# Issuing the products of V and of yT in turn, matmul by matmul, in a graph attention kernel

## The chip, the core and the metric

The kernel runs on one core of one Trainium2 chip. The core has five engines that run side by side and meet only through semaphores: TensorE (PE) multiplies, VectorE (DVE), ScalarE (ACT) and GpSimd (POOL) work element by element, and SyncE (SP) starts the transfers. The metric is the device time of one execution, in microseconds (us). Lower is better.

## The reference

For each of 128 graphs with 128 nodes of 512 features (`x`) and an adjacency matrix `adj`:

```python
output = feature @ weight
q, k = feature @ wq, feature @ wk
alpha = q @ k.T                       # 128 x 128 for each graph
alpha = maximum(alpha, 0) * (graph != 0)
alpha = softmax(alpha, axis=1)
x = layernorm(x + alpha @ output)
```

Everything is float32.

## The kernel before

The kernel takes the graphs in 64 pairs. It forms M = wq wkT once, then for each pair yT = M-product of xT, and V, which holds x times the weights and, in the same matmuls, the raw attention scores alpha. Each float32 operand is split into a high and a low part (`_hi`, `_lo`), and a product of two operands takes three matmuls for each of two chunks of 128, so six matmuls: high by high, high by low, low by high (`product`, L315). The splitting is work of the other engines: ACT makes the high part, DVE or POOL the low part.

Both V and yT are computed with a Strassen-like scheme: seven block products, in the order A11, S2, S1, S3, A12, A22, S4 (`PRODUCTS`), with sums of blocks between them. A product of yT (`y_product`) is six matmuls with 256 moving columns. A product of V (`v_product`) is six matmuls with 384 moving columns for A11, A12, A22 and S1 (they read `wy_hi`, `wy_lo`) and with 256 for S2, S3 and S4 (they read `wr_hi`, `wr_lo`). The products go to six accumulator banks: `v_a`, `v_b`, `v_c` for V and `y_a`, `y_b`, `y_c` for yT.

A *half* (`half(r, k)`) is the unit of the loop. It computes V of pair q = 4r + k and yT of pair q + 2, in turn product by product: A11 of V, A11 of yT, S2 of V, S2 of yT, and so on. Between A12 and A22 it runs `attend`, six matmuls of 512 columns for the pair before. So a half has 90 matmuls. Where k is even (slot 0) this text calls it an even half, otherwise an odd half. `half` runs 60 times: twice for round 0, four times for each of the rounds 1 to 14 (13 of them in the loop), twice in the last round. What comes before it (`first_step`, `first_half`) and after it (`last_pairs`) is written out.

The order on each engine is written out by hand. Semaphores tie them: `v_done` and `y_done` count products (the last matmul of a product raises them), and TensorE waits for what DVE, ACT and POOL make. The names that matter here:

- `v_c21`, L1043 on DVE: adds the A22 product of V. It opens the stretch of DVE that is followed below. `alpha_added`, `masked_done` follow it.
- `y_c21`, then `y_d_second` (L1084, odd halves): the A22 product of yT and a difference of blocks. ACT then makes `y_hi_d_c21` (L736), DVE `y_lo_d_c21` (L1040, raises `y_dc21_lo`), then DVE the low part of a block of x (L1040, `xo_lo`).
- At the head of the next half DVE runs `row_max` (L1148), `y_c12_add` (raises `y_c12`; it adds the S4 product of the half before and so frees bank `y_c`), `v_u2_add` and `y_u2_add`.
- Before the S1 product of V TensorE waits for `v_c12`, `y_lo_done` and `y_dc21_lo`; before the S1 product of yT for `y_c12`.

Of the kernel before, what the change touches and what calls it, by code (L numbers as in the profile page):

```python
# [13 lines left out]
P = 128  # L14
BANK = 512
HALF = 256
# [6 lines left out]
A11, A12, A22, S1, S2, S3, S4 = range(7)  # L23
# [7 lines left out]
FIRST = 2  # L31
# [4 lines left out]
def graph_attention_layernorm(nc, xt, x, adjt, w, wqt, wkt, out):  # L36
# [10 lines left out]
    with ctx:  # L47
# [7 lines left out]
        m_hi, m_lo = sb("m_hi", [P, 7, 2, HALF], F32R), sb("m_lo", [P, 7, 2, HALF], F32R)  # L55

        minus_half = sb("minus_half", [P, 2])
        wy_hi, wy_lo = sb("wy_hi", [P, 4, 2, BANK], F32R), sb("wy_lo", [P, 4, 2, BANK], F32R)
        wr_hi, wr_lo = sb("wr_hi", [P, 3, 2, HALF], F32R), sb("wr_lo", [P, 3, 2, HALF], F32R)
# [24 lines left out]
        xo_hi = [xo_hi0, sb("xo_hi1", [P, 7, 2, HALF], F32R)]  # L84
        xo_lo = [xo_lo0, sb("xo_lo1", [P, 7, 2, HALF], F32R)]
# [18 lines left out]
        v_a, v_b, v_c, y_a, y_b, y_c = bank[0:6]  # L104
# [30 lines left out]
        def v_cols(t, s):  # L135
            return t[:, P:P + HALF] if s == 0 else t[:, 0:HALF]
# [12 lines left out]
        def both_slots(t):  # L149
# [10 lines left out]
        m_done, y_done, v_done, attn_done = sem("m_done"), sem("y_done"), sem("v_done"), sem("attn_done")  # L160
# [3 lines left out]
        m_copied, m_hi_done, m_split = sem("m_copied"), sem("m_hi_done"), sem("m_split")  # L164
# [4 lines left out]
        first_v_done, first_v_hi, first_v_lo = sem("first_v_done"), sem("first_v_hi"), sem("first_v_lo")  # L169
        mt_done = sem("mt_done")  # L170
        wt_done, w_hi_done, wt_hi_done = sem("wt_done"), sem("w_hi_done"), sem("wt_hi_done")
        w_split, wt_split = sem("w_split"), sem("wt_split")

        x_hi_done = [sem(f"x_hi_done{s}") for s in range(2)]
        y_s1, y_c11_hi, y_c11_copied, y_hi_done = sem("y_s1"), sem("y_c11_hi"), sem("y_c11_copied"), sem("y_hi_done")
        v_s1, v_c11_hi, v_rest_hi, alpha_copied = sem("v_s1"), sem("v_c11_hi"), sem("v_rest_hi"), sem("alpha_copied")
        exp_done, p_hi_done, squared, normalised = sem("exp_done"), sem("p_hi_done"), sem("squared"), sem("normalised")

        x_lo_a = [sem(f"x_lo_a{s}") for s in range(2)]
        y_u2, y_u3, y_c22, y_c21, y_c12, y_c11_lo = (  # L180
            sem("y_u2"), sem("y_u3"), sem("y_c22"), sem("y_c21"), sem("y_c12"), sem("y_c11_lo"))
        v_u2, v_u3, v_c22, v_c21, v_c12, v_c11_lo, v_rest_lo = (
            sem("v_u2"), sem("v_u3"), sem("v_c22"), sem("v_c21"), sem("v_c12"), sem("v_c11_lo"), sem("v_rest_lo"))
        y_d_second, y_dc21_lo = sem("y_d_second"), sem("y_dc21_lo")
# [29 lines left out]
        def there(r, k):  # L214

            return not isinstance(r, int) or 0 <= 4 * r + k < pairs
# [97 lines left out]
        def _(pe):  # L314
# [9 lines left out]
            def y_product(k, j, s, to, opens=False):  # L324
                cols = slice(j * P, (j + 1) * P)
                return product(to[:, 0:HALF], (m_hi[:, k, :, cols], m_lo[:, k, :, cols]),
                               (xo_hi[s][:, k, :, :], xo_lo[s][:, k, :, :]), opens).then_inc(y_done, 1)

            def v_product(k, slot, s, to, opens=False):
                nodes_of = slice(slot * P, (slot + 1) * P)  # L330
                left = xo_hi[s][:, k, :, nodes_of], xo_lo[s][:, k, :, nodes_of]
                if k in (A11, A12, A22, S1):
                    cols = slice(slot * P, slot * P + HALF + P)
                    to, right = to[:, 0:HALF + P], (wy_hi[:, k, :, cols], wy_lo[:, k, :, cols])
                else:
                    to, right = v_cols(to, slot), (wr_hi[:, k - S2, :, :], wr_lo[:, k - S2, :, :])
                return product(to, left, right, opens).then_inc(v_done, 1)
# [36 lines left out]
            def first_half(k):  # L374
# [57 lines left out]
                y(S4, y_c, 0)  # L432
                whole_v(A22, A12, slot, v_b[:, right], False)

            def half(r, k):

                q = r * 4 + k
                u = q + 2
                n, m = q - FIRST, u - FIRST
                slot, j = k % 2, k % 2  # L440
                group = r * 2 + k // 2 - 1
                next_group = group + 1
                s, s_next = k // 2 % 2, (k // 2 + 1) % 2
                has_v, has_y = there(r, k), there(r, k + 2)
                after_v = seven(r, k - 1)

                if has_v:

                    pe.wait_ge(y_c11_lo, n - slot + 2)
                    if slot == 1:  # L450
                        pe.wait_ge(y_lo_done, group * 3 + 2)
                    if after_v:
                        pe.wait_ge(v_c11_lo, n)
                    else:
                        pe.wait_ge(first_v_lo, 3 * FIRST - 1)
                        pe.wait_ge(m_split, M_PARTS)
                    v_product(A11, slot, s, v_a, opens=True)
                if has_y:
                    if j == 0:
                        pe.wait_ge(x_lo_a[1], next_group * 2 + 1)  # L460
                    pe.wait_ge(y_c11_lo, m)
                    y_product(A11, j, s_next, y_a, opens=True)
                if has_v:
                    if after_v:
                        pe.wait_ge(v_c21, n)
                        pe.wait_ge(alpha_added, n)
                    else:
                        pe.wait_ge(first_v_lo, 3 * FIRST)
                        pe.wait_ge(wt_split, 1)
                    v_product(S2, slot, s, v_b, opens=True)  # L470
                if has_y:
                    if j == 0:
                        pe.wait_ge(x_lo_s[1], next_group * 2 + 1)
                    pe.wait_ge(y_c21, m)
                    y_product(S2, j, s_next, y_b, opens=True)
                if has_v:
                    if after_v:
                        pe.wait_ge(v_c12, n)
                    else:
                        pe.wait_ge(wt_split, 2)  # L480
                    if slot == 0:
                        pe.wait_ge(y_lo_done, group * 3 + 1)
                    pe.wait_ge(y_dc21_lo, group + 1)
                    v_product(S1, slot, s, v_c, opens=True)
                if has_y:
                    pe.wait_ge(y_c12, m)
                    y_product(S1, j, s_next, y_c, opens=True)
                if has_v:
                    pe.wait_ge(v_u2, n + 1)
                    v_product(S3, slot, s, v_b)  # L490
                if has_y:
                    pe.wait_ge(y_u2, m + 1)
                    y_product(S3, j, s_next, y_b)
                if has_v:
                    pe.wait_ge(v_s1, n + 1)
                    pe.wait_ge(y_lo_done, group * 3 + 3)
                    v_product(A12, slot, s, v_a)
                if has_y:
                    if j == 0:
                        pe.wait_ge(x_lo_a[1], next_group * 2 + 2)  # L500
                    pe.wait_ge(y_s1, m + 1)
                    y_product(A12, j, s_next, y_a)
                if there(r, k - 1):
                    attend(r, k - 1)
                if has_v:
                    if not after_v:
                        pe.wait_ge(wt_split, 3)
                    pe.wait_ge(v_u3, n + 1)
                    v_product(A22, slot, s, v_b)
                if has_y:  # L510
                    pe.wait_ge(y_u3, m + 1)
                    y_product(A22, j, s_next, y_b)
                if has_v:
                    if not after_v:
                        pe.wait_ge(w_split, W_PARTS)
                    pe.wait_ge(v_c22, n + 1)
                    v_product(S4, slot, s, v_c)
                if has_y:
                    if j == 0:
                        pe.wait_ge(x_lo_s[1], next_group * 2 + 2)  # L520
                    pe.wait_ge(y_c22, m + 1)
                    y_product(S4, j, s_next, y_c)

            def attend(r, k):
                q = r * 4 + k
                s = k % 2
                pe.wait_ge(p_lo_done, q + 1)
                if seven(r, k):
                    pe.wait_ge(v_c11_lo, q - FIRST + 1)
                    pe.wait_ge(v_rest_lo, q - FIRST + 1)  # L530
                else:
                    pe.wait_ge(first_v_lo, 3 * (q + 1))
                if there(r, k - 1):
                    pe.wait_ge(residual_done, q * 2)
                for b in range(2):
                    cols = slice(b * d, (b + 1) * d)
                    terms = [(p_hi, v_hi[s]), (p_hi, v_lo[s]), (p_lo, v_hi[s])]
                    for n, (p, v) in enumerate(terms):
                        last = nc.tensor.matmul(attended[b], p[:, b, :], v[:, cols], start=n == 0, stop=n == 2)  # L539
                    last.then_inc(attn_done, 1)  # L540
# [1144 lines left out]
```

## Time and profile before

| | us |
|---|---|
| median of 3 runs | 839.82 (839.54 to 840.02) |
| profiled execution | 839.07 |
| its span, first to last instruction | 837.3 |

| engine | busy us | share of the span |
|---|---|---|
| PE (matmul) | 828.3 | 99% |
| PEld (weight load) | 805.0 | 96% |
| DVE | 719.7 | 86% |
| ACT | 622.7 | 74% |
| POOL | 641.3 | 77% |

Matmuls are pipelined: each starts before the one ahead of it has ended, so the duration of a row (0.28 us for 256 columns) is longer than the distance between two starts (0.12 us). Distances between starts tell the pace. The mean granted clock of TensorE was 0.998 of full speed.

### The profile page before, as it was taken

The numbers are of one execution on the slowest core, as the hardware profiler recorded it, in microseconds if no ns is written. First come the engines' busy times: TensorE is split into PE (matmuls) and PEld (weight loads), VectorE is DVE, ScalarE is ACT, GpSimd is POOL, SyncE is SP. The second block draws the span as 40 slices with busy tenths as digits, with TensorE's granted clock in tenths as the row PEclk, the third lists the DMA queues.
The fourth block names the chain that finished last, engine by engine and source line by source line (L and its number), as shares of the span: only waits on it lengthen the run. The fifth ranks groups of instructions, "written<-read, shape, count | busy, mean of one in ns | idle before, by whom it ended". The sixth has DMA issues, their size and how long they took to land.

```text
span 837.3 us, 19933 instructions
## 1 busy us (share of the span) xinstructions
PE 828.3 (99%) x5815; PEld 805.0 (96%) x5815; DVE 719.7 (86%) x1811; ACT 622.7 (74%) x1634; POOL 641.3 (77%) x700
## 2 busy tenths in 40 slices
PE   9999999999999999999999999999999999999996
PEld 6999999999999999999999999999999999999995
DVE  6988888988888888888888888888889888889877
ACT  5577777777777777877777777777777777777775
POOL 2798787778778788778788788787788787788543
PEclk9999999999999999999999999999999999999999
DMA  8134443344344344343334343344343344343233
GB/s 296 47 97 154 141 139 132 124 130 153 131 145 132 113 138 157 116 159 132 113 134 160 113 162 128 117 132 163 113 157 118 132 132 151 125 154 118 89 120 127
DMA packets 55017, 112.78 MB, mean 135 GB/s; under 512 B 4304, under 2 KB 12752, under 8 KB 54992
## 3 DMA queue, kind: packets, MB, share of 16 engines
q1 hardware_dynamic: 54560, 111.69, 40.3%
q10 hardware_dynamic: 432, 0.79, 0.3%
q8 instruction: 12, 0.20, 0.1%
q14 instruction: 13, 0.11, 0.0%
HBM read 78.91 MB, written 33.55 MB: 134 GB/s over the span
## 4 chain that ended last, share of the span: by engine, by line
PE 99%; DVE 0%; POOL 0%; POOLq 0%; issue 0%; DVEq 0%; ACT 0%
PE banks L320 87%; PE banks L539 10%; PE banks L620 1%; PE banks L618 1%; DVE x_in L1392 0%; POOLq L47 0%; POOL rstd L1529 0%; PE banks L549 0%; DVE x_in L1463 0%; DVEq L47 0%; DVE v_lo L1040 0%; ACT v_hi L1026 0%; DVE zeros L1298 0%; POOL offset L1531 0%; DVE neg_mean L1444 0%
## 5 line engine op out<-in xcount | busy, mean ns | idle before, releaser
L320 PE MATMUL banks<-xo_hi,m_hi 128*128 128x256 f32 (+1 forms) x884 | 249.4, 282 | 0.0
L320 PE MATMUL banks<-xo_lo,m_hi 128*128 128x256 f32 (+1 forms) x884 | 248.9, 282 | 0.0
L320 PE MATMUL banks<-xo_hi,m_lo 128*128 128x256 f32 (+1 forms) x884 | 248.4, 281 | 0.0
L320 PE MATMUL banks<-wy_hi,xo_hi 128*128 128x384 f32 (+1 forms) x532 | 178.0, 335 | 0.0
L320 PE MATMUL banks<-wy_hi,xo_lo 128*128 128x384 f32 (+1 forms) x532 | 177.3, 333 | 0.0
L320 PE MATMUL banks<-wy_lo,xo_hi 128*128 128x384 f32 (+1 forms) x532 | 177.0, 333 | 0.0
L1470 POOL TENSOR_TENSOR xo_lo<-raw,xo_hi 128x768 fp32r<-128x768 f32 (+1 forms) x122 | 170.4, 1398 | 0.0
L320 PEld LDWEIGHTS banks<-xo_lo,m_hi 128*128 128x128 f32 x884 | 166.4, 188 | 0.8
L320 PEld LDWEIGHTS banks<-xo_hi,m_lo 128*128 128x128 f32 x884 | 166.1, 188 | 0.7
L320 PEld LDWEIGHTS banks<-xo_hi,m_hi 128*128 128x128 f32 x884 | 165.7, 187 | 1.1
L1043 DVE TENSOR_TENSOR vt<-banks,vt 128x256 f32<-128x256 f32 x305 | 127.3, 417 | 30.8 <-PE banks L320 27.9
L1043 DVE TENSOR_TENSOR yt<-banks,yt 128x256 f32<-128x256 f32 x310 | 129.5, 418 | 25.4 <-ACT yt L708 15.3
L1470 POOL TENSOR_TENSOR wy_lo<-yt,wy_hi 128x384 fp32r<-128x384 f32 (+2 forms) x93 | 101.8, 1095 | 58.5 <-ACT wy_hi L723 32.8
L1529 POOL TENSOR_TENSOR rstd<-var_eps,minus_half 128x2 f32<-128x2 f32 x63 | 45.3, 719 | 91.6 <-DVE var_eps L1183 88.2
L1040 DVE TENSOR_TENSOR xo_lo<-raw,xo_hi 128x256 fp32r<-128x256 f32 (+1 forms) x126 | 113.8, 905 | 0.3 <-ACT xo_hi L856 0.2
L802 ACT ACTIVATE x_in<-x_in,offset,rstd 128x512 f32<-128x512 f32 x122 | 92.9, 809 | 24.9 <-POOL offset L1531 24.9
L320 PE MATMUL banks<-wr_hi,xo_lo 128*128 128x256 f32 x370 | 104.2, 282 | 0.0
L320 PE MATMUL banks<-wr_hi,xo_hi 128*128 128x256 f32 x370 | 104.0, 281 | 0.0
L320 PE MATMUL banks<-wr_lo,xo_hi 128*128 128x256 f32 x370 | 103.9, 281 | 0.0
L320 PEld LDWEIGHTS banks<-wy_hi,xo_hi 128*128 128x128 f32 x532 | 99.9, 188 | 2.4
L320 PEld LDWEIGHTS banks<-wy_lo,xo_hi 128*128 128x128 f32 x532 | 99.9, 188 | 2.4
L320 PEld LDWEIGHTS banks<-wy_hi,xo_lo 128*128 128x128 f32 x532 | 99.9, 188 | 0.0
(164 smaller groups left out, 1896.4 us busy)
## 6 DMA issues: line engine op xcount, KB each, us to landing
x_in<-in_x SPq DMA_DIRECT2D x64, 512.0 KB, 4.0
raw<-in_xt SPq DMA_DIRECT2D x62, 512.0 KB, 3.3
out_y<-x_in SPq DMA_DIRECT2D x62, 512.0 KB, 3.0
adj_in<-in_adjt SPq DMA_DIRECT2D x64, 128.0 KB, 2.2
wqt_raw<-in_wqt SPq DMA_DIRECT2D x4, 256.0 KB, 5.2
w_raw<-in_w SPq DMA_DIRECT2D x2, 512.0 KB, 7.4
out_y<-x_in SPq DMA_DIRECT2D x3, 256.0 KB, 2.3
wkt_raw<-in_wkt ACTq DMA_DIRECT2D x2, 256.0 KB, 4.3
```

The lines of the kernel that those rows point to most:

```text
L320: last = nc.tensor.matmul(to, lt[:, c, :], rt[:, c, :], start=opens and c == n == 0, stop=c == 1 and n == 2, skip_group_check=not opens)
L539: last = nc.tensor.matmul(attended[b], p[:, b, :], v[:, cols], start=n == 0, stop=n == 2)
L618: nc.tensor.matmul(bank[2], zeros[:, 0:P], zeros[:, :], start=True, stop=True)
L620: return nc.tensor.matmul(m_bank[i], a[:, o, i * P:(i + 1) * P], b[:, o, :], start=first, stop=last)
L802: last = nc.scalar.activation(x_in[s][:, b, :], x_in[s][:, b, :], ACT.Identity, bias=offset[t][:, b:b + 1], scale=rstd[t][:, b:b + 1])
L1040: return nc.vector.tensor_tensor(lo, whole, hi.bitcast(F32), ALU.subtract)
L1043: return nc.vector.tensor_tensor(to, one, other, ALU.add)
L1470: return nc.gpsimd.tensor_tensor(lo, whole, hi.bitcast(F32), ALU.subtract)
L1529: nc.gpsimd.tensor_tensor(rstd[t][:, :], var_eps[t][:, :], minus_half[:, :], ALU.pow).then_inc(rstd_done, 1)
```

## The change

In the loop each pair of products is issued by one function, `both`, which alternates: a matmul of V, a matmul of yT, and so on, twelve in all. The waits of both products stand ahead of the first matmul, and the last two matmuls raise `v_done` and `y_done`. The arithmetic, the operands, the banks and the order within a product are the same. The code ahead of the loop and behind it, and the other engines, are the same.

```diff
+            def both(k, slot, s, v_to, s_next, y_to, opens=False):
...
+                for c in range(2):
+                    for n, (a, b) in enumerate([(0, 0), (0, 1), (1, 0)]):
+                        first, last = opens and c == n == 0, c == 1 and n == 2
+                        of_v = nc.tensor.matmul(v_to, v_left[a][:, c, :], v_right[b][:, c, :], start=first, stop=last,
+                                                skip_group_check=not opens)
+                        of_y = nc.tensor.matmul(y_to, y_left[a][:, c, :], y_right[b][:, c, :], start=first, stop=last,
+                                                skip_group_check=not opens)
+                of_v.then_inc(v_done, 1)
+                of_y.then_inc(y_done, 1)
...
-                if has_v:
-                    if after_v:
-                        pe.wait_ge(v_c12, n)
-                    else:
-                        pe.wait_ge(wt_split, 2)
-                    if slot == 0:
-                        pe.wait_ge(y_lo_done, group * 3 + 1)
-                    pe.wait_ge(y_dc21_lo, group + 1)
-                    v_product(S1, slot, s, v_c, opens=True)
-                if has_y:
-                    pe.wait_ge(y_c12, m)
-                    y_product(S1, j, s_next, y_c, opens=True)
...
+                if after_v:
+                    pe.wait_ge(v_c12, n)
+                else:
+                    pe.wait_ge(wt_split, 2)
+                if slot == 0:
+                    pe.wait_ge(y_lo_done, group * 3 + 1)
+                pe.wait_ge(y_dc21_lo, group + 1)
+                pe.wait_ge(y_c12, m)
+                both(S1, slot, s, v_c, s_next, y_c, opens=True)
```

The other six products are changed in the same way.

The first place is TensorE at the S1 products of an even half in the loop. The 384-column matmuls are those of V, the ones with `m_hi` or `m_lo` those of yT. Before:

```order
L482 ISA [waits v_c12]
L320 MATMUL banks<-wy_hi,xo_hi0 128x384 [waits y_dc21_lo,y_lo_done]
L320 MATMUL banks<-wy_lo,xo_hi0 128x384
L320 MATMUL banks<-wy_hi,xo_lo0 128x384
L320 MATMUL banks<-wy_hi,xo_hi0 128x384
L320 MATMUL banks<-wy_lo,xo_hi0 128x384
L320 MATMUL banks<-wy_hi,xo_lo0 128x384
L320 MATMUL banks<-xo_hi1,m_hi 128x256 [waits y_c12]
L320 MATMUL banks<-xo_lo1,m_hi 128x256
```

And of the changed kernel, the same place:

```order
L496 ISA [waits v_c12]
L450 MATMUL banks<-wy_hi,xo_hi0 128x384 [waits y_c12,y_dc21_lo,y_lo_done]
L452 MATMUL banks<-xo_hi1,m_hi 128x256
L450 MATMUL banks<-wy_lo,xo_hi0 128x384
L452 MATMUL banks<-xo_lo1,m_hi 128x256
L450 MATMUL banks<-wy_hi,xo_lo0 128x384
L452 MATMUL banks<-xo_hi1,m_lo 128x256
```

The wait for `y_c12` has moved from the seventh matmul to the first.

The second place is TensorE at the A22 products, behind `attend` (`v_hi`, `p_lo`). Before:

```order
L539 MATMUL banks<-v_hi1,p_lo 128x512
L320 MATMUL banks<-wy_hi,xo_hi0 128x384 [waits v_u3]
L320 MATMUL banks<-wy_lo,xo_hi0 128x384
L320 MATMUL banks<-wy_hi,xo_lo0 128x384
L320 MATMUL banks<-wy_hi,xo_hi0 128x384
L320 MATMUL banks<-wy_lo,xo_hi0 128x384
L320 MATMUL banks<-wy_hi,xo_lo0 128x384
L320 MATMUL banks<-xo_hi1,m_hi 128x256 [waits y_u3]
```

And of the changed kernel, from the first matmul of A22 to its last:

```order
L450 MATMUL banks<-wy_hi,xo_hi0 128x384 [waits y_u3,v_u3]
L452 MATMUL banks<-xo_hi1,m_hi 128x256
L450 MATMUL banks<-wy_lo,xo_hi0 128x384
L452 MATMUL banks<-xo_lo1,m_hi 128x256
L450 MATMUL banks<-wy_hi,xo_lo0 128x384
L452 MATMUL banks<-xo_hi1,m_lo 128x256
L450 MATMUL banks<-wy_hi,xo_hi0 128x384
L452 MATMUL banks<-xo_hi1,m_hi 128x256
L450 MATMUL banks<-wy_lo,xo_hi0 128x384
L452 MATMUL banks<-xo_lo1,m_hi 128x256
L450 MATMUL banks<-wy_hi,xo_lo0 128x384
L452 MATMUL banks<-xo_hi1,m_lo 128x256
```

The last matmul of V, which raises `v_done`, was the sixth of the twelve and is now the eleventh. The last of yT is the twelfth in both.

## Rows read from the trace of the kernel before

**Rows 1.** The page: busy time by engine, and the chain that ended last.
```profile
PE 828.3 (99%) x5815; PEld 805.0 (96%) x5815; DVE 719.7 (86%) x1811; ACT 622.7 (74%) x1634; POOL 641.3 (77%) x700
...
PE 99%; DVE 0%; POOL 0%; POOLq 0%; issue 0%; DVEq 0%; ACT 0%
```
**Rows 2.** Waits of TensorE: engine, line, releaser: us in total, times, longest.
```profile
PE banks L618 <- DVE zeros L1298: 1.2, 1, 1.2
```
**Rows 3.** Timeline, TensorE: start, duration, instruction; A22 (odd half) to S3 (even half).
```profile
403.92 0.33 PE L320 MATMUL banks<-wy_hi,xo_hi 128*128 128x384 f32 x1
...
404.80 0.34 PE L320 MATMUL banks<-wy_hi,xo_lo 128*128 128x384 f32 x1
404.97 0.28 PE L320 MATMUL banks<-xo_hi,m_hi 128*128 128x256 f32 x1
...
405.69 0.28 PE L320 MATMUL banks<-wr_hi,xo_hi 128*128 128x256 f32 x1
...
410.26 0.34 PE L320 MATMUL banks<-wy_hi,xo_hi 128*128 128x384 f32 x1
...
411.31 0.28 PE L320 MATMUL banks<-xo_hi,m_hi 128*128 128x256 f32 x1
...
411.89 0.28 PE L320 MATMUL banks<-xo_hi,m_lo 128*128 128x256 f32 x1
412.01 0.28 PE L320 MATMUL banks<-wr_hi,xo_hi 128*128 128x256 f32 x1
```
**Rows 4.** Timeline, DVE, the same stretch.
```profile
405.20 0.42 DVE L1043 TENSOR_TENSOR vt<-banks,vt 128x256 f32<-128x256 f32 x1
...
407.72 1.02 DVE L1040 TENSOR_TENSOR wy_lo<-yt,wy_hi 128x512 fp32r<-128x512 f32 x1 [0.35 <-ACT wy_hi L736]
...
410.14 0.41 DVE L1043 TENSOR_TENSOR yt<-banks,yt 128x256 f32<-128x256 f32 x1
...
411.39 0.42 DVE L1043 TENSOR_TENSOR yt<-banks,yt 128x256 f32<-128x256 f32 x1 [0.51 <-ACT yt L708]
```
**Rows 5.** Timeline, DVE and TensorE: the last of the 29 even halves.
```profile
789.01 0.41 DVE L1043 TENSOR_TENSOR yt<-banks,yt 128x256 f32<-128x256 f32 x1
789.06 0.34 PE L320 MATMUL banks<-wy_hi,xo_hi 128*128 128x384 f32 x1
```
**Rows 6.** Timeline, DVE and TensorE: the first of them.
```profile
81.71 0.41 DVE L1043 TENSOR_TENSOR yt<-banks,yt 128x256 f32<-128x256 f32 x1
81.83 0.34 PE L320 MATMUL banks<-wy_hi,xo_hi 128*128 128x384 f32 x1
```
**Rows 7.** Timeline, DVE and TensorE: the one late S1 of yT.
```profile
132.87 0.41 DVE L1043 TENSOR_TENSOR yt<-banks,yt 128x256 f32<-128x256 f32 x1
133.38 0.34 PE L320 MATMUL banks<-xo_hi,m_hi 128*128 128x256 f32 x1
133.56 0.28 PE L320 MATMUL banks<-xo_lo,m_hi 128*128 128x256 f32 x1
```
**Rows 8.** Timeline, TensorE and DVE: a DVE instruction that waited for A22 of V.
```profile
126.87 0.34 PE L320 MATMUL banks<-wy_hi,xo_lo 128*128 128x384 f32 x1
127.25 0.42 DVE L1043 TENSOR_TENSOR vt<-banks,vt 128x256 f32<-128x256 f32 x1 [0.18 <-PE banks L320]
```
**Rows 9.** Timeline, an odd half: ACT's copy of alpha, DVE's y_c12, TensorE's S1 of V.
```profile
424.13 0.27 ACT L765 COPY alpha_part<-banks 128x128 f32<-128x128 f32 x1 [0.80 <-PE banks L320]
...
421.09 0.41 DVE L1043 TENSOR_TENSOR yt<-banks,yt 128x256 f32<-128x256 f32 x1
422.89 0.34 PE L320 MATMUL banks<-wy_hi,xo_hi 128*128 128x384 f32 x1
```
**Rows 10.** Timeline, TensorE: 20 matmuls that change bank each time, then 24 that hardly do.
```profile
6.89 1.08 PE L620 MATMUL banks<-wk_hi,wq_lo 128*128 128x512 f32 x4
...
11.45 0.61 PE L620 MATMUL banks<-wk_hi,wq_hi 128*128 128x512 f32 x2
...
16.89 0.39 PE L320 MATMUL banks<-xo_hi,m_hi 128*128 128x512 f32 x1
```

More of the change, by code:

```diff
@@ L433, in first_half @@
                 whole_v(A22, A12, slot, v_b[:, right], False)
+            def both(k, slot, s, v_to, s_next, y_to, opens=False):
+                nodes_of, cols = slice(slot * P, (slot + 1) * P), slice(slot * P, (slot + 1) * P)
+                v_left = xo_hi[s][:, k, :, nodes_of], xo_lo[s][:, k, :, nodes_of]
+                if k in (A11, A12, A22, S1):
+                    wide = slice(slot * P, slot * P + HALF + P)
+                    v_to, v_right = v_to[:, 0:HALF + P], (wy_hi[:, k, :, wide], wy_lo[:, k, :, wide])
+                else:
+                    v_to, v_right = v_cols(v_to, slot), (wr_hi[:, k - S2, :, :], wr_lo[:, k - S2, :, :])
+                y_to = y_to[:, 0:HALF]
+                y_left = m_hi[:, k, :, cols], m_lo[:, k, :, cols]
+                y_right = xo_hi[s_next][:, k, :, :], xo_lo[s_next][:, k, :, :]
+                for c in range(2):
[7 more added lines that the diff above has]
+                of_y.then_inc(y_done, 1)
             def half(r, k):
@@ L443, in half @@
                 s, s_next = k // 2 % 2, (k // 2 + 1) % 2
-                has_v, has_y = there(r, k), there(r, k + 2)
                 after_v = seven(r, k - 1)
-                if has_v:
-                    pe.wait_ge(y_c11_lo, n - slot + 2)
-                    if slot == 1:
-                        pe.wait_ge(y_lo_done, group * 3 + 2)
-                    if after_v:
-                        pe.wait_ge(v_c11_lo, n)
-                    else:
-                        pe.wait_ge(first_v_lo, 3 * FIRST - 1)
-                        pe.wait_ge(m_split, M_PARTS)
-                    v_product(A11, slot, s, v_a, opens=True)
@@ L458, in half @@
-                if has_y:
[L459 to L477, printed above, removed]
-                        pe.wait_ge(v_c12, n)
-                    else:
-                        pe.wait_ge(wt_split, 2)
-                    if slot == 0:
-                        pe.wait_ge(y_lo_done, group * 3 + 1)
-                    pe.wait_ge(y_dc21_lo, group + 1)
-                    v_product(S1, slot, s, v_c, opens=True)
@@ L485, in half @@
-                if has_y:
-                    pe.wait_ge(y_c12, m)
-                    y_product(S1, j, s_next, y_c, opens=True)
[L488 to L522, printed above, removed]
+                pe.wait_ge(y_c11_lo, n - slot + 2)
@@ new lines, in half @@
+                if slot == 1:
+                    pe.wait_ge(y_lo_done, group * 3 + 2)
+                if after_v:
+                    pe.wait_ge(v_c11_lo, n)
+                else:
+                    pe.wait_ge(first_v_lo, 3 * FIRST - 1)
+                    pe.wait_ge(m_split, M_PARTS)
+                if j == 0:
+                    pe.wait_ge(x_lo_a[1], next_group * 2 + 1)
+                pe.wait_ge(y_c11_lo, m)
+                both(A11, slot, s, v_a, s_next, y_a, opens=True)
+                if after_v:
+                    pe.wait_ge(v_c21, n)
+                    pe.wait_ge(alpha_added, n)
+                else:
+                    pe.wait_ge(first_v_lo, 3 * FIRST)
+                    pe.wait_ge(wt_split, 1)
@@ new lines, in half @@
+                if j == 0:
+                    pe.wait_ge(x_lo_s[1], next_group * 2 + 1)
+                pe.wait_ge(y_c21, m)
+                both(S2, slot, s, v_b, s_next, y_b, opens=True)
+                if after_v:
+                    pe.wait_ge(v_c12, n)
+                else:
+                    pe.wait_ge(wt_split, 2)
[3 more added lines that the diff above has]
+                pe.wait_ge(y_c12, m)
@@ new lines, in half @@
+                both(S1, slot, s, v_c, s_next, y_c, opens=True)
+                pe.wait_ge(v_u2, n + 1)
+                pe.wait_ge(y_u2, m + 1)
+                both(S3, slot, s, v_b, s_next, y_b)
+                pe.wait_ge(v_s1, n + 1)
+                pe.wait_ge(y_lo_done, group * 3 + 3)
+                if j == 0:
+                    pe.wait_ge(x_lo_a[1], next_group * 2 + 2)
+                pe.wait_ge(y_s1, m + 1)
+                both(A12, slot, s, v_a, s_next, y_a)
+                attend(r, k - 1)
@@ new lines, in half @@
+                if not after_v:
+                    pe.wait_ge(wt_split, 3)
+                pe.wait_ge(v_u3, n + 1)
+                pe.wait_ge(y_u3, m + 1)
+                both(A22, slot, s, v_b, s_next, y_b)
+                if not after_v:
+                    pe.wait_ge(w_split, W_PARTS)
+                pe.wait_ge(v_c22, n + 1)
+                if j == 0:
+                    pe.wait_ge(x_lo_s[1], next_group * 2 + 2)
+                pe.wait_ge(y_c22, m + 1)
+                both(S4, slot, s, v_c, s_next, y_c)
```

## The prediction

> **What bounds the kernel now.** Read the page first: TensorE is busy 99% of the span, and the chain that ended last lies on it for 99% [rows 1]. Then the waits, of TensorE alone: its one listed wait is the start of the program [rows 2]. So in the loop nothing is ever late for TensorE by enough to be listed, and the time is the number of matmuls by their pace. Such a kernel gains only from fewer or faster matmuls, and loses by anything that comes late. The change removes no matmul. What must be read next is how close to late the other engines are, and that the waits view can't tell: it shows idle time, not margin. The timelines of TensorE and DVE, laid beside each other over one even half, show it. DVE's `y_c12_add` ends at 410.14 + 0.41 = 410.55 [rows 4]. The S1 product of V starts at 410.26, the S1 product of yT, the one that waits for `y_c12`, at 411.31 [rows 3]. The margin is there only because six matmuls of V stand ahead.
>
> **The change, part by part.**
>
> *Pace of the matmuls.* Same count, same columns. New is that every matmul goes to another bank than the one before it. Within a product the distances are (404.80 - 403.92) / 5 = 0.176 us for 384 columns and (411.89 - 411.31) / 5 = 0.116 for 256. At the change from V to yT the distance is 404.97 - 404.80 = 0.17, from yT to V 412.01 - 411.89 = 0.12 [rows 3]. A pair of both is 0.292 within products and 0.29 at the changes. `both` has five more such pairs than before, in 7 products of 60 halves: 2100. At 0.002 each that is 4 us less, with the rows' step of 0.01 no better than a bound. The other bound is at the start of the program, where 20 matmuls of 512 columns that go round four banks take 11.45 - 6.89 = 4.56, 0.228 each, and 24 that mostly stay in one take 16.89 - 11.45 = 5.44, 0.2267 each [rows 10]. Changing would cost 0.0013 by that, in (84 - 14) x 60 = 4200 places 5.5 us. I take -1, nearer the row from the loop itself.
>
> *The merged wait at S1 of an even half.* The first matmul of V now waits for `y_c12` too. In this half it would start at 410.26, and `y_c12` is there at 410.55: 0.29 late. The same 0.29 stands in the first such half (81.71 + 0.41 against 81.83 [rows 6]), and 0.36 in the last (789.01 + 0.41 against 789.06 [rows 5]), 29 in all. The 30th, the first even half of `half`, follows code that isn't changed and isn't counted.
>
> *Waking TensorE.* How soon it goes on is shown at one place: there `y_c12` ended at 132.87 + 0.41 = 133.28, the first matmul behind it is recorded at 133.38, and the next comes 0.18 later where 0.12 is usual [rows 7]. So the first really ran from 133.56 - 0.12 = 133.44, 0.16 after the add had ended. That is 0.16 more.
>
> *The products of V end later.* The last matmul of A22 of V starts at 404.80 now. As the eleventh of twelve it starts at 405.69 - 0.12 - 0.17 = 405.40 [rows 3]. DVE gets it 0.38 after that start (127.25 against 126.87, a place where it waited for nothing else [rows 8]), at 405.78. Now it begins `v_c21` at 405.20 [rows 4]. From there to `y_c12` DVE works in a fixed order, `v_c21`, alpha and its mask, `y_c21`, the difference, `v_c12`, the low parts, the row maximum, with 0.35 us of idle time that waits for ACT, which itself waits for the difference. There is nothing in it to take up a delay: 5.35 us from 405.20 to 410.55. So `y_c12` moves by 405.78 - 405.20 = 0.58. A second path gives about the same: in an odd half ACT's copy of alpha is idle 0.80 us and waits for S1 of V [rows 9], whose last matmul also moves by 0.6; the masks' exponent, `p_hi`, DVE's `p_lo` and all that DVE does up to `v_c21` stand behind it. The two are in parallel, not a sum.
>
> *Sum.* 0.29 + 0.16 + 0.58 = 1.03 us in each of 29 halves, 29.9 us. In one even half the chain was longer, S1 of yT itself was late there [rows 7]: V of S1 started 1.05 before 133.38, and the add ended 0.95 after that, 0.66 more than 0.29. With it 30.5, with the pace 29.5. Bounds of a stall: 0.45 if none of the delay arrived, and 1.2 if both paths of the delay were to add part of their 0.58.
>
> *What doesn't wait.* Odd halves: `y_c12` ends at 421.50, S1 of V starts at 422.89 [rows 9], a margin of 1.39 against 0.74. S3 of the same even half: `y_u2` ends at 411.39 + 0.42 = 411.81 [rows 4], 412.39 with the delay, usable at 412.55. S1 began at 410.26 + 1.03 and lasts 1.75 (410.26 to 412.01), so S3 is due at 413.04. It would wait if S1 didn't. The products due behind the stall are later by 1.03 and what they need by less, so the stall isn't passed on twice. It does not heal either: the next odd half ends its A22 of V relative to the matmuls as late as this one.
>
> The profiled execution took 839.07, its span 837.3. 839.07 + 29.5 = 868.6. The median of the runs is 0.75 above the profiled one, so about 869.
>
> **A rule against the row.** From 256 to 512 columns a matmul grows from 0.116 to 0.228 us [rows 3, 10], 0.112 for 256 columns, so 0.004 of a matmul of 256 is not columns. That is the most that another order could take away, and rows 3 show no more than 0.001 of it at a change of bank.
> The Trainium skill, "TensorE: Matmul & The Clock Gate", section Back-to-back issue gap, gives the isolated warm gap as the columns over 2.4 GHz plus 2.5 ns, so 0.1625 us for 384 and 0.1092 for 256. By it a pair of this kernel carries 0.020 us that is no part of the pace, and if staying in one bank were the cause, some 40 us would go, and the time would be an estimated 830. The changes of bank in rows 3 speak against that reading.
>
> **The rivals.**
> 1. *The delay is absorbed.* Only the late wait itself shows: DVE would have to make up 0.58 us between A22 and `y_c12`. For it: 0.35 us of idle time in the stretch. Against: it is ACT's answer to DVE's own result. 29 x 0.45 + 0.66 - 1 = 12.7, so 852.5.
> 2. *More comes late.* The delay reaches ACT and POOL too, and DVE has to wait for them a second time within the stretch, or S3 or A22 waits as well. A second piece of idle time like the 0.35 of rows 4 in each of the 29 is 10.2 us: 879. Against: ACT and POOL have their work from the same delayed results and had time left.
> 3. *Not slower: `y_c12` is there in time.* S1 of V in even halves waits only if `y_c12` comes less than 0.16 us before it. It would have to come 1.03 us earlier than worked out. For it: that a merged wait is only as late as its latest part, and TensorE had no waits [rows 2]. Against: 29 halves with the add ended after the start. It leaves the pace alone: 839.8 - 1 = 839.
> 4. *A stream of alternating matmuls is faster than one change of bank shows.* At most the 0.004 of above in each of 84 x 60 = 5040 matmuls, 20 us. Between A22 of an odd half and S1 of the next (4.86 of two halves) DVE and not TensorE sets the time, so some four fifths of it count, 16: 870 - 16 = 854, still slower. Only with a gain beyond what the rows leave, and the stalls smaller as well, does it come out ahead of before.
>
> **How the numbers follow.** Forecast, stalls of about 1.03 in 29 even halves: 0.72, with a range of its own of 864 to 876 (0.95 to 1.1 for a stall, most of -4 to +5.5 for the pace). Rival 1: 0.10. Rival 2: 0.09. Rival 3: 0.05. Rival 4: 0.04. The range for 8 in 10 covers the forecast and reaches to rival 1 on one side and to rival 2 on the other: 852 to 878. A change within 0.2% (1.7 us) is what a measurement of this kernel can't tell from none. Slower by more than that: 0.72 + 0.10 + 0.09, and rival 4 but for 0.01, 0.94. Within: 0.03 of rival 3. Faster by more: the other 0.02 of rival 3, where the pace gains its 4 us, and 0.01 of rival 4, 0.03.
>
> **What would show it.** In the profile after: a new row in the waits of TensorE, some 29 times, released by DVE's add into `yt` (L1043), about 0.9 to 1.1 us each and some 30 in all; TensorE's share of the span down from 99% to about 95%; even halves longer by about 1.03 us, odd halves as long as now; the distance from the start of A22 of V to DVE's `v_c21` up from 1.28 (403.92 to 405.20) to about 1.86; twelve matmuls of a 384 and 256 pair in 1.75 us. Even halves with stalls of 0.45 would prove rival 1, waits in odd halves or before S3 rival 2, no waits rival 3, and twelve matmuls in clearly under 1.75 us rival 4. The prediction fails if `y_c12` isn't what ends the wait, or if the distances between matmuls move by over 0.002 us.

## The result, and the profile after

| | before | after |
|---|---|---|
| median, us | 839.68 (839.02 to 840.02, 6 runs) | 871.24 (871.06 to 871.88, 6 runs) |
| profiled execution, us | 839.07 | 871.06 |
| its span, us | 837.3 | 869.3 |

The ratio is 1.0379, 95% interval 1.0368 to 1.0390: the change makes the kernel 31.6 us slower, where 29.5 were forecast. The profiled runs differ by 32.0 in span.

Busy time and the chain that ended last, from the page of the changed kernel (before: [rows 1]):

```profile
PE 835.2 (96%) x5815; PEld 805.6 (93%) x5815; DVE 714.3 (82%) x1811; ACT 627.8 (72%) x1634; POOL 636.7 (73%) x700
...
PE 59%; DVE 26%; issue 10%; ACT 4%; DVEq 1%; POOL 0%; POOLq 0%; ACTq 0%
```

The chain, which lay on TensorE for 99%, now lies on it for 59% and runs over DVE for 26% and ACT for 4%.

The waits of TensorE and of its weight loads (engine, line, releaser: us in total, times, longest; before: [rows 2]):

```profile
PE banks L450 <- DVE yt L1042: 25.1, 29, 1.0
...
PEld banks L450 <- issue: 30.1, 29, 1.1
```

29 times the first matmul of `both` waits for DVE's add into `yt`. The matmul row says 25.1 us, the weight load's 30.1. A wait holds the load as well as the matmul, and the idle time is counted from the modelled end of the matmul before, so both rows are short of what was lost. The distance between starts tells it. One such place, by the timeline (start, duration, instruction; first TensorE and its weight load, then DVE):

```profile
417.99 0.34 PE L450 MATMUL banks<-wy_hi,xo_hi 128*128 128x384 f32 x1
...
419.45 0.34 PE L450 MATMUL banks<-wy_hi,xo_lo 128*128 128x384 f32 x1
...
424.19 0.27 PE L452 MATMUL banks<-xo_hi,m_lo 128*128 128x256 f32 x1
425.34 0.41 PE L450 MATMUL banks<-wy_hi,xo_hi 128*128 128x384 f32 x1 [0.88 <-DVE yt L1042]
425.59 0.28 PE L452 MATMUL banks<-xo_hi,m_hi 128*128 128x256 f32 x1
...
425.31 0.19 PEld L450 LDWEIGHTS banks<-wy_hi,xo_hi 128*128 128x128 f32 x1 [1.05 <-issue]
...
419.86 0.42 DVE L1042 TENSOR_TENSOR vt<-banks,vt 128x256 f32<-128x256 f32 x1
...
421.17 0.51 DVE L1083 TENSOR_TENSOR yt<-yt 128x256 f32<-128x256 f32 x1
...
424.79 0.41 DVE L1042 TENSOR_TENSOR yt<-banks,yt 128x256 f32<-128x256 f32 x1
```

S1 was due at 424.19 + 0.12 = 424.31. `y_c12` ended at 424.79 + 0.41 = 425.20, the weight load started at 425.31, and the second matmul at 425.59, so the first, of 384 columns, really ran from 425.59 - 0.175 = 425.415. Lost: 1.10 us. Over the 29 places the excess of the two distances (into S1's first matmul and from it to the second) is 1.026 + 0.075 = 1.10 on average, 31.9 in all, of the 32.0 by which the spans differ. No other distance in the loop is stretched 29 times.

The chain behind it is as worked out: `v_c21` starts 419.86 - 417.99 = 1.87 after A22 of V (1.28 before [rows 3, 4]), and from there to the end of `y_c12` it is 5.34 us (5.35 before).

### The profile page after: what moved, and what is told of

Its sections match the earlier page's. It is cut to its first block, busy times and chain, and to the rows that moved or that the text cites. A ratio compares the mean times of both kernels' runs of the same rounds, so it can differ in the third digit from the quotient of the medians.

```text
span 869.3 us, 20038 instructions
## 1 busy us (share of the span) xinstructions
PE 835.2 (96%) x5815; PEld 805.6 (93%) x5815; DVE 714.3 (82%) x1811; ACT 627.8 (72%) x1634; POOL 636.7 (73%) x700
## 4 chain that ended last, share of the span: by engine, by line
PE 59%; DVE 26%; issue 10%; ACT 4%; DVEq 1%; POOL 0%; POOLq 0%; ACTq 0%
PE banks L450 27%; PE banks L452 20%; DVE xo_lo L1039 7%; PE banks L320 6%; PE banks L538 5%; DVE x_in L1175 4%; DVE yt L1042 4%; DVE vt L1042 3%; ACT wy_hi L735 2%; DVE yt L1083 2%; ACT p_hi L782 2%; DVE wy_lo L1039 2%; DVE p_lo L1164 2%; PE banks L619 1%; DVE neg_max L1147 1%
## 5 line engine op out<-in xcount | busy, mean ns | idle before, releaser
L452 PE MATMUL banks<-xo_lo,m_hi 128*128 128x256 f32 x840 | 235.1, 280 | 0.0
L452 PE MATMUL banks<-xo_hi,m_lo 128*128 128x256 f32 x840 | 234.9, 280 | 0.0
L452 PE MATMUL banks<-xo_hi,m_hi 128*128 128x256 f32 x840 | 234.8, 280 | 0.0
L450 PE MATMUL banks<-wy_hi,xo_hi 128*128 128x384 f32 x480 | 164.1, 342 | 25.1 <-DVE yt L1042 25.1
L450 PE MATMUL banks<-wy_hi,xo_lo 128*128 128x384 f32 x480 | 162.0, 337 | 0.0
L450 PE MATMUL banks<-wy_lo,xo_hi 128*128 128x384 f32 x480 | 161.6, 337 | 0.0
L452 PEld LDWEIGHTS banks<-xo_lo,m_hi 128*128 128x128 f32 x840 | 158.7, 189 | 0.0
L450 PEld LDWEIGHTS banks<-wy_hi,xo_hi 128*128 128x128 f32 x480 | 90.0, 188 | 32.6 <-issue 30.1
L450 PEld LDWEIGHTS banks<-wy_lo,xo_hi 128*128 128x128 f32 x480 | 90.1, 188 | 0.0
L450 PEld LDWEIGHTS banks<-wy_hi,xo_lo 128*128 128x128 f32 x480 | 90.1, 188 | 0.0
```

The lines of the kernel that those rows point to most:

```text
L450: of_v = nc.tensor.matmul(v_to, v_left[a][:, c, :], v_right[b][:, c, :], start=first, stop=last, skip_group_check=not opens)
L452: of_y = nc.tensor.matmul(y_to, y_left[a][:, c, :], y_right[b][:, c, :], start=first, stop=last, skip_group_check=not opens)
```

## The experiments

"The excess" is, as above, the distance between the starts of two matmuls less its usual length.

**Merged waits without alternating.** `both` issues the six matmuls of V, then the six of yT:

```diff
+                def one(to, left, right):
+                    for c in range(2):
+                        for n, (a, b) in enumerate([(0, 0), (0, 1), (1, 0)]):
...
+                    one(v_to, v_left, v_right).then_inc(v_done, 1)
...
+                    one(y_to, y_left, y_right).then_inc(y_done, 1)
```

> The waits of both products stand ahead of the first matmul, but six matmuls of V are issued and then six of yT, as before. Theory (the time is lost in a wait at S1 of even halves that is the sum of 0.29 late, about 0.2 to wake TensorE, and 0.58 because V ends later): only the first two terms are left, 29 x 0.5 = 14.5 us, 854.5 us. Rival A (merging the waits alone makes the loss, wherever V ends): 871. Rival B (issuing in turn makes the loss, not the waits): 840.

Measured: 855.27 us, ratio 1.0184 (1.0167 to 1.0201). The excess at S1 of even halves is 0.446 + 0.075 = 0.52 in 29 places. So both rivals are out: the merged waits alone cost 15 us, and alternating adds the other 16.

**One wait moved.** In the kernel before:

```diff
                     pe.wait_ge(y_dc21_lo, group + 1)
+                    pe.wait_ge(y_c12, m)
                     v_product(S1, slot, s, v_c, opens=True)
                 if has_y:
-                    pe.wait_ge(y_c12, m)
```

> The kernel before with one wait moved: y_c12 is waited for ahead of S1 of V. Theory: this is the only one of the moved waits that is late, so the time is that of the kernel with all waits merged and nothing alternated, 854.5 us. Rival (several of the moved waits cost something each): clearly under that one, by 3 us or more.

Measured: 855.06 us, ratio 1.0185 (1.0168 to 1.0202), the same as with all waits merged. The waits of its TensorE:

```profile
PE banks L320 <- DVE yt L1043: 8.1, 29, 0.3
...
PEld banks L320 <- issue: 13.2, 29, 0.5
```

So of the eleven waits that the merging moves in an even half (seven in an odd one) one matters, and moving it by six matmuls costs 15 us. Its add ends 0.29 us after S1 is due, on average of the 29 places. The other 0.22 of the 0.52 is what TensorE takes to go on.

**Alternating, each product with its own waits.** `between` holds the waits of the product of yT:

```diff
                         of_v = nc.tensor.matmul(v_to, v_left[a][:, c, :], v_right[b][:, c, :], start=first, stop=last,
                                                 skip_group_check=not opens)
+                        if c == n == 0:
+                            between()
                         of_y = nc.tensor.matmul(y_to, y_left[a][:, c, :], y_right[b][:, c, :], start=first, stop=last,
                                                 skip_group_check=not opens)
```

> Alternating matmuls, but each product's waits stand ahead of its own first matmul, so y_c12 is waited for at the second matmul of S1 and not at the first. Theory: the wait comes one 384-column matmul later, 29 x 0.175 = 5 us less than the changed kernel: 866 us. Rival (merging is what costs, and with own waits the margin is back): about 840.

Measured: 865.12 us, ratio 1.0302 (1.0285 to 1.0320). The wait has gone to the second matmul:

```profile
PEld banks L454 <- DVE yt L1036: 24.9, 29, 0.9
```

The excess is 0.759 + 0.104 = 0.86 there, against 1.10: 0.175 less because the wait comes one matmul later, and 0.06 less because TensorE goes on 0.16 us after the add and not 0.22 (see "S1 apart"). Giving each product its own waits back doesn't bring back the margin: in a strict alternation the second product starts one matmul after the first.

**Where the 0.58 comes from.** Two paths were named, over A22 of V and over S1 of V in odd halves (ACT's copy of alpha, `p_hi`, `p_lo`). Each was taken out alone, then both, by issuing the named product six and six in `both` and leaving the waits merged. The diff is of both; the kernels with one have one half of the condition:

```diff
+                if k == A22 or k == S1 and slot == 1:
+                    one(v_to, v_left, v_right).then_inc(v_done, 1)
...
+                    one(y_to, y_left, y_right).then_inc(y_done, 1)
+                    return
```

> As changed, but the matmuls of A22 are not alternated (waits still merged), so A22 of V is done 0.6 us sooner. Theory (two parallel paths delay DVE, A22 of V itself and, in odd halves, S1 of V over ACT's copy of alpha, p_hi and p_lo): the other path keeps DVE late, 871 us, at most 1.5 us less. Rival (A22 of V is the path): 0.58 x 29 = 17 us less, 854.

Measured: 870.82 us, excess 1.022 + 0.075. As expected.

> As changed, but neither A22 nor S1 of odd halves is alternated. Theory: both paths are as early as before, the delay of 0.58 is gone, 29 x 0.5 us is left: 854.5 us. Rival (a third path, over S3 or A12 of V, is as late): above 862.

Measured: 854.82 us, excess 0.448 + 0.077 = 0.525. As expected: with both paths as early as before, the 0.58 is gone, though five products still alternate and all waits are merged.

> As changed, but the matmuls of S1 in odd halves are not alternated (waits still merged), so alpha is there 0.6 us sooner. Theory: the path over A22 of V keeps DVE late, 871 us, at most 1.5 us less. Rival (the copy of alpha is the path): 854.

Measured: 890.82 us, excess 1.670 + 0.076. This missed by 20 us, and on the wrong side: a result that comes sooner made the kernel slower.

**S1 apart.** S1 is issued six and six with its own waits, as before the change; the rest is as changed.

```diff
-                pe.wait_ge(y_c12, m)
-                both(S1, slot, s, v_c, s_next, y_c, opens=True)
+                both(S1, slot, s, v_c, s_next, y_c, opens=True, between=lambda: pe.wait_ge(y_c12, m))
```

> As changed, but S1 alone is issued one product after the other with its own waits. Theory: S1 waits no more, and so S3, whose merged wait asks for y_u2 ahead of its first matmul, does: y_u2 is usable at 411.81 + 0.58 + 0.2 = 412.59 in the time of the kernel before, S3 of V is due at 412.01, a stall of 0.57 in 29 halves, 16.5 us: 856 us. Rival (S3 has margin of its own): 841.

Measured: 873.59 us, ratio 1.0407 (1.0390 to 1.0424). The waits of its TensorE:

```profile
PEld banks L462 <- DVE yt L1053: 13.0, 26, 0.5
PEld banks L450 <- DVE yt L1053: 11.0, 28, 0.7
PEld banks L450 <- issue: 7.7, 17, 0.5
```

S3 waits as expected (L462 here, excess 0.456 + 0.103 = 0.56 in 29 places, 16.2 us, expected 0.57). But S1 waits too, at its first matmul in 17 places (for `y_dc21_lo`, 8.7 us) and at its seventh in 28 (9.7 us), which was not expected: 873.59 where 856 was forecast.

S3 of this kernel also shows what TensorE takes to go on. DVE's add that raises `y_u2`, the weight load of S3's first matmul, and the second matmul, at an earlier and at a late place of the loop:

```profile
428.48 0.42 DVE L1053 TENSOR_TENSOR yt<-banks,yt 128x256 f32<-128x256 f32 x1 [0.51 <-ACT yt L718]
...
428.96 0.19 PEld L462 LDWEIGHTS banks<-wr_hi,xo_hi 128*128 128x128 f32 x1 [0.50 <-DVE yt L1053]
...
429.18 0.28 PE L464 MATMUL banks<-xo_hi,m_hi 128*128 128x256 f32 x1
```
```profile
771.73 0.43 DVE L1053 TENSOR_TENSOR yt<-banks,yt 128x256 f32<-128x256 f32 x1 [0.41 <-ACT yt L718]
...
772.27 0.19 PEld L462 LDWEIGHTS banks<-wr_hi,xo_hi 128*128 128x128 f32 x1 [0.46 <-issue]
...
772.50 0.28 PE L464 MATMUL banks<-xo_hi,m_hi 128*128 128x256 f32 x1
```

At the first the load starts 0.06 after the add's end (428.90) and the matmul really runs from 429.18 - 0.12 = 429.06, 0.16 after it. At the second the load starts 0.11 after the end (772.16) and the matmul runs from 772.38, 0.22 after it. In the first kind, 26 of the 29 places, the load itself waits for the late semaphore. In the other three the load waits for another one, and the late one is taken by an instruction ahead of it that does nothing but wait for 0.05 us; the profile then names "issue" as what ended the load's wait. It is the same matmul in both, so neither its width nor its operand makes the 0.06. In the changed kernel S1 has the second kind: one such instruction takes `y_c12` and `y_dc21_lo` together, at 425.23 in the place shown above, and the load waits for a third semaphore (count; ns least, median, most; first and last us):

```profile
L498 PEldq EVENT_SEMAPHORE  x60: 51/51/51, 56.4 to 831.3; - x60
```

**S1 and S3 apart.** The same for S3 and its wait for `y_u2`.

> As changed, but S1 and S3 are issued one product after the other with their own waits; the other five alternate with merged waits. Theory: y_c12 (0.58 later than before) is usable 1.05 to 1.10 after the start of S1 of V and is wanted 1.05 after it, y_u2 has 0.1 to spare: stalls of 0.05 at most, 840 to 842 us. Rival (the pace of alternating matmuls, or other merged waits, cost): 5 alternating products of 7 keep five sevenths of the loss, 862.

Measured: 865.04 us, ratio 1.0304 (1.0287 to 1.0321). Missed by 23 us. The excess at S1's first two matmuls is 0.51 in 28 places (14.3 us), released by DVE's low part for `y_dc21_lo`. Another 4.3 us is lost at S1's seventh matmul and 5.4 at A22 of even halves.

**Why three kernels missed.** In all three S1 of odd halves is not alternated and A22 is. `v_c21` still waits for A22 of V, and DVE's difference starts 3.26 to 3.31 us after the start of A22 (3.17 in the changed kernel; medians of 29 places). But POOL's low part starts at 3.06 to 3.07 and not at 3.36, and so ahead of DVE. The two engines' timelines in the changed kernel against the one with S1 of odd halves apart, DVE's difference `yt<-yt` and POOL's low part `wy_lo`. Changed kernel:

```profile
421.17 0.51 DVE L1083 TENSOR_TENSOR yt<-yt 128x256 f32<-128x256 f32 x1
...
421.36 1.48 POOL L1469 TENSOR_TENSOR wy_lo<-yt,wy_hi 128x512 fp32r<-128x512 f32 x1
```

S1 of odd halves apart:

```profile
431.23 1.33 DVE L1095 TENSOR_TENSOR yt<-yt 128x256 f32<-128x256 f32 x1
...
430.98 1.29 POOL L1481 TENSOR_TENSOR wy_lo<-yt,wy_hi 128x512 fp32r<-128x512 f32 x1 [0.27 <-ACT wy_hi L742]
```

Where DVE starts first, its instruction takes 0.51 and POOL's 1.48. Where POOL starts first, POOL's takes 1.29 and DVE's 1.33: it ends 0.29 after POOL's (432.56 against 432.27). The difference stands in the chain to `y_c12`. The means of the 31 differences (line, shapes, count | busy us, mean ns | idle before), first of the changed kernel, then of S1 of odd halves apart:

```profile
L1083 DVE TENSOR_TENSOR yt<-yt 128x256 f32<-128x256 f32 x31 | 17.4, 561 | 1.1
```
```profile
L1095 DVE TENSOR_TENSOR yt<-yt 128x256 f32<-128x256 f32 x31 | 40.2, 1297 | 1.1
```

1.30 against 0.56, and `y_c12` ends 0.66 later after A22 (7.87 against 7.21), as some of the 0.74 comes back in the instructions behind. It is so without exception: taking all 14 kernels, DVE's difference took 1.07 us or more in each of the 111 places where POOL's instruction had started first, and ended 0.28 us after POOL's in every one; it took at most 0.52 in each of the 309 where it started first itself. The Trainium skill, "SBUF — State Buffer", section SBUF: two separate sides, says that DVE and GpSimd share a pair of ports as an exclusive lock, that whichever starts first holds it for the whole instruction, and that a DVE instruction with two SBUF inputs against a GpSimd one that reads SBUF is such a case. Both traces agree on who waits: 0.25 us between the two starts decide it. That DVE's whole 0.43 to 0.52 us would come behind POOL's end they don't show, as it ends only 0.28 behind it.

To test it, one wait was added on POOL in two of the three kernels (for the one with S1 alone apart the reading rests on its trace, where POOL is first in 30 of 30 places and the difference takes 1.30), so that its low part can't start ahead of DVE's difference:

```diff
                 if j == 1 and there(r, k + 1):
+                    pool.wait_ge(y_c21, r * 4 + k + 1)
                     y_lo_second_slot(r, k + 1)
```

> The kernel with S1 of odd halves not alternated (890.82 where 871 was expected), with the same wait added on POOL. Theory: the difference on DVE goes from 1.30 back to 0.56 us, the stall at S1 of even halves from 1.75 back to 1.10, and the time to 871 us, which also settles that the path over A22 of V is enough by itself. Rival (not alternating S1 in odd halves costs by itself): 885 or more.

Measured: 872.87 us, 18 us of the 20 missed are back, excess 1.058 + 0.075, the difference on DVE:

```profile
L1095 DVE TENSOR_TENSOR yt<-yt 128x256 f32<-128x256 f32 x31 | 13.8, 446 | 1.1
```

> The kernel with S1 and S3 apart (865.04 where 840 to 842 was expected), with one wait added on POOL: its low part of yT (wy_lo, 512 elements) waits for y_c21, the DVE add just ahead of DVE's difference yt<-yt. Theory (in that kernel POOL's instruction starts 0.2 us ahead of DVE's difference, which then takes 1.35 us and not 0.56, and that is the whole miss): DVE is first again, the difference takes 0.56, and the time is 840 to 842 us. Rival (DVE is late in that kernel for another reason, such as the alternating products that are left): 860 or more.

Measured: 845.96 us, ratio 1.0072 (1.0055 to 1.0089). 19 of the 23 us missed are back, and S1 waits no more. The rest is a third merged wait, at A22 of even halves: an excess of 0.07 + 0.07 there and 0.06 in `attend`, in 25 to 28 places, 5.5 us. One such place, the second of a pair of DVE's adds into `yt` apart (the first raises `y_u3`), and the load that waits:

```profile
419.59 0.87 DVE L1052 TENSOR_TENSOR yt<-banks,yt 128x256 f32<-128x256 f32 x2
...
420.12 0.19 PEld L462 LDWEIGHTS banks<-wy_hi,xo_hi 128*128 128x128 f32 x1 [0.30 <-issue]
```

`y_u3` is there at about 420.00, and A22, whose `attend` began at 418.66, was due at about 420.09: an add that ends 0.09 us before it is needed is late, because TensorE needs 0.22. In the kernel before it was wanted six matmuls later, and in the changed kernel the stall at S1 had covered it.

**DVE's order changed.** TensorE as in the changed kernel. On DVE the add `y_c12` of even halves goes to the end of the odd half before:

```diff
-                if there(r, k + 1) and there(r, k - 1):
+                if there(r, k + 1) and there(r, k - 1) and (k % 2 == 1 or not seven(r, k - 1)):
                     y_c12_add(r, k + 1)
...
                 if k % 2 == 1 and there(r, k + 2):
                     y_lo_d_c21(r, k + 2)
+                if k % 2 == 1 and there(r, k + 3):
+                    y_c12_add(r, k + 2)
                 if k % 2 == 1 and there(r, k + 4):
                     x_lo_part(r, k + 4, A12, S1, 3, x_lo_a)
```

> TensorE as in the changed kernel. On DVE the add that raises y_c12 is moved from the head of an even half to the end of the odd one, ahead of the low part of a block of x, and so comes about 1.5 us sooner. Theory (the loss is DVE's order against the merged wait): y_c12 is usable 0.5 before S1 is due, y_u2 just when S3 is, stalls of 0 to 0.05, 840 to 842 us. Rival (alternating matmuls themselves run slower, or TensorE pays for its merged waits): 850 or more.

Measured: 841.02 us, ratio 1.0020 (1.0011 to 1.0029). No wait of TensorE in the loop is left but single ones:

```profile
PE banks L450 <- DVE yt L1042: 0.2, 1, 0.2
...
PEld banks L450 <- issue: 0.6, 2, 0.4
```

> The kernel before with the same move on DVE. Theory: TensorE had no waits, so nothing is won, 839.7 us, within 0.2%; with the kernel above it gives the pace of alternating matmuls alone, which the distances between starts put at +0.7 us. Rival (hidden waits in the kernel before): 2 us less.

Measured: 839.53 us, ratio 0.9999 (0.9989 to 1.0008). So with the stall gone alternating costs 841.02 - 839.53 = 1.5 us, by the medians of 11 runs each. Where they go isn't shown: the profiled execution is the shortest of its eleven (838.75, the others 840.76 to 842.48) and has a span 0.8 us shorter than the profiled one of the kernel before with the same move. In it single stalls take 1.5 us (0.87 at S2 and S1 of the first even half, 0.26 at one S1 near the end of the loop, 0.41 behind the loop), and all other distances of the loop sum to 2.3 us less. So in this execution the pace gains and doesn't cost the 0.7 us that was expected. None of the kernels beats the one before.

## Why the prediction held, and where its steps were off

- *The place, the count and the releaser*: S1 of even halves, 29 times, DVE's add into `yt`. As forecast. That only this one wait mattered is shown by the two kernels at 855.
- *0.29 late*: unchanged, `y_c12` minus its delay of 0.59 ends 0.30 after S1 is due, in the place shown and on average of the 29.
- *Waking TensorE, 0.16*: this term was too small. It is 0.22, 425.415 - 425.20 in the place shown and 0.218 to 0.226 in each of the 29. The 0.16 came from a place where the weight load itself waited for `y_c12` [rows 7]. Merging the waits changes the kind of the wait: in the changed kernel a waiting instruction ahead of the load takes it, and that costs 0.06 more (0.16 against 0.22 at the same matmul, "S1 apart"). The prediction took the price of one kind for the other. The 0.07 by which the stall came out longer, 29 times, is this 0.06 and the 0.01 of the line above.
- *0.58 of delay*: 1.10 - 0.52 = 0.58. That it is one delay on two parallel paths, not a sum, is shown: without the path over A22 871, without the one over S1 of odd halves 873 (with the wait added on POOL), without both 855.
- *One longer chain, 0.66*: missed, though small. At that place of the kernel before DVE's difference took 1.19 us, as where POOL comes first. In the changed kernel the largest excess of the 29 is in the last, 1.19, and none is 0.66 above the mean.
- *Pace, -1 us*: nearly nothing in the end. A pair of 384 and 256 columns takes 0.1752 + 0.1170 = 0.2922 without the stalled places, against 0.1749 + 0.1173 = 0.2922 within products before. All distances of the loop but the stalled ones sum to 757.25 us against 757.61: 1.1 less in the alternated products, 0.8 more in `attend`, which wasn't changed. Ahead of the loop and behind it TensorE takes 0.5 us more, and two stalls of 0.06 of the kernel before are gone, so all that isn't the 29 stalls comes to +0.1.
- *The sum*: the terms of a stall were short by 29 x 0.07 = 2.0 us, the longer chain gave 0.7 too much, and the -1 should have been +0.1: 29.5 + 2.0 - 0.7 + 1.1 = 31.9, of 32.0 between the spans. That the forecast is off by only 2 is in part luck, as the 0.7 works against the other two.
- *What doesn't wait*: S3 has margin only because S1 waits; with S1 apart it did wait, 0.56. What the prediction didn't see is A22 of even halves, the next in the row.
- The rivals: nothing of the delay was absorbed (rival 1), no second wait arose in the changed kernel (rival 2), the wait was there (rival 3), and the pace gained no more than 0.4 us (rival 4). The isolated gap of the Trainium skill, "TensorE: Matmul & The Clock Gate", section Back-to-back issue gap, would make a pair 0.020 us shorter, and the traces don't agree: a pair takes 0.292 in both kernels.

The loss with its parts: 29 x 0.30 = 8.7 us because the wait was asked for six matmuls sooner, 29 x 0.22 = 6.4 because TensorE must be woken, 29 x 0.58 = 16.8 because V ends five matmuls later.

Open: the two kinds of wait are read from the traces, and no kernel was made to change the kind alone. Of the 0.22, 0.11 lies ahead of the weight load and the rest between it and the matmul's real start, which wasn't taken apart. Why `attend` takes 0.8 us more isn't known either, nor where the 1.5 us of the kernel with DVE's order changed go.

## What to carry to other kernels

Where an engine is busy 99% and waits for nothing, measure for each wait how long before its use it is met. Merging two waits takes from the margin all the work that stood between them, and alternating two products makes the first end almost as late as the second. Either is invisible until one margin goes below what the engine needs to go on (0.16 to 0.22 us here, not zero), and then it is paid in every round of the loop. Before another engine's work is moved sooner, look at what runs beside it: on DVE and GpSimd, who starts first decides who is held up.

## What the runs showed of the hardware

- TensorE goes on 0.22 us after the end of the DVE instruction that it waits for (29 places of the changed kernel, and 29 in each of the two kernels at 855) where an instruction of its own takes the wait, and 0.16 after it where the weight load itself does (26 places of S3 with S1 apart, 29 with own waits). An instruction that ends less than that ahead of its use already costs time: 0.14 us at A22 where the add ended 0.09 before it was needed.
- Changing the accumulator bank and the moving operand's width at every matmul costs nothing that the trace shows: 0.2922 us for a pair in both kernels, and 757.25 against 757.61 us for the loop without its stalls.
- A DVE subtraction of 128 x 256 in SBUF took at most 0.52 us where it started ahead of GpSimd's instruction (309 places), and 1.30 on average where it started 0.25 behind it, always ending 0.28 after GpSimd's (111 places). In this kernel that was worth 18 to 19 us, more than half of what the change itself cost.
